# Graph network layer on one core: the node stage unrolled, with deeper loads, relu in place and the second table cleared by SyncE

**Profiler page.** One profiled execution on the slowest core, in us unless ns is written; L12 is line 12 of the kernel. 1 busy time (PEld: TensorE's weight loads), 2 busy tenths in 40 slices (PEclk: granted clock), 3 DMA queues, 4 the chain that ended last, 5 costly groups with the idle time before them and its releaser, 6 DMA issues.

```text
span 2767.9 us, 44319 instructions
## 1 busy us (share of the span) xinstructions
PE 2263.1 (82%) x11396; PEld 1771.0 (64%) x11396; DVE 1762.7 (64%) x4487; ACT 1637.4 (59%) x2694; POOL 2042.4 (74%) x1601
## 2 busy tenths in 40 slices
PE   5888878878888888888888888888888888888736
PEld 4666666666667666666766666666676666666523
DVE  5566656656666766766666666666666667666546
ACT  5756556556556556656666566565565566566345
POOL 0277777788888888888888888888888888888720
PEclk9988888988888888888888888888888888888868
DMA  7877666666666666666666666666666666665563
GB/s 249 242 137 131 138 131 131 137 124 123 123 122 124 124 124 124 123 122 123 125 123 124 121 123 125 123 123 123 122 124 124 123 124 122 123 125 111 93 190 123
DMA packets 253163, 364.43 MB, mean 132 GB/s; under 512 B 65616, under 2 KB 167312, under 8 KB 253136
## 3 DMA queue, kind: packets, MB, share of 16 engines
q0 software_dynamic: 153504, 218.99, 46.6%
q1 hardware_dynamic: 97696, 138.11, 17.3%
q10 hardware_dynamic: 1936, 7.01, 0.6%
HBM read 234.32 MB, written 129.64 MB: 131 GB/s over the span
## 4 chain that ended last, share of the span: by engine, by line
issue 37%; POOL 28%; PE 13%; DMA 11%; ACT 5%; DVE 3%; POOLq 1%; SPq 1%; ACTq 0%; DVEq 0%
POOL agg L516 15%; POOL work L496 13%; DMA agg<-work,target 7%; PE z3a L805 3%; PE z L757 3%; PE z3b L805 2%; DMA work<-env_d 2%; PE z2a L770 1%; DMA work<-hn_tab,dst_c 1%; DMA x_sb<-x 1%; ACT L579 1%; ACT work L646 1%; PE z2b L770 1%; ACT work L579 1%; PE cps L793 1%
## 5 line engine op out<-in xcount | busy, mean ns | idle before, releaser
L516 POOL DMA_INDIRECT agg<-work,target x784 | 1244.9, 1588 | 258.4 <-issue 231.1
L496 POOL DMA_INDIRECT work<-hn_tab,dst_c x784 | 782.9, 999 | 316.6 <-issue 234.9
L770 PE MATMUL z2a<-a_p,w_p 64*128 64x512 f32 x588 | 241.5, 527 | 373.7 <-DVE a_p L1005 369.9
L805 PE MATMUL z3a<-a_p,f_p 128*128 128x512 f32 x1176 | 481.3, 557 | 0.0
L992 DVE TENSOR_TENSOR target<-is_dup,src_c 128x8 int32<-128x8 f32 x98 | 16.4, 167 | 620.8 <-DMA agg<-work,target 620.8
L805 PEld LDWEIGHTS z3a<-a_p,f_p 128*128 128x128 f32 x1176 | 288.0, 252 | 190.0 <-issue 133.4
L770 PEld LDWEIGHTS z2a<-a_p,w_p 64*128 64x128 f32 x588 | 119.9, 234 | 421.1 <-DVE a_p L1005 389.9
L629 ACT ACTIVATE a_p<-z2a,b_sb 128x512 fp32r<-128x512 f32 x196 | 135.0, 689 | 372.9 <-PE z2a L770 372.3
L822 PE MATMUL wa<-f_p,a_p 128*128 128x256 f32 x2352 | 353.2, 296 | 0.0
L822 PE MATMUL wb<-f_p,a_p 128*128 128x256 f32 x2352 | 351.7, 295 | 0.0
L805 PE MATMUL z3b<-a_p,f_p 128*128 128x512 f32 x1176 | 313.6, 403 | 0.0
(11 more groups left out here) (166 smaller groups left out, 4040.7 us busy)
## 6 DMA issues: line engine op xcount, KB each, us to landing
src_r_all<-src_rows SPq DMA_DIRECT2D x196, 256.0 KB
work<-dist SPq DMA_DIRECT2D x196, 128.0 KB
work<-env_d SPq DMA_DIRECT2D x196, 128.0 KB
work<-agg SPq DMA_DIRECT2D x20, 640.0 KB, 5.2
work<-hn_tab,dst_c POOLq DMA_INDIRECT x784, 3.7
agg<-work,target POOLq DMA_INDIRECT x784, 4.0
x_sb<-x SPq DMA_DIRECT2D x10, 640.0 KB, 6.2
agg<-own SPq DMA_DIRECT2D x10, 640.0 KB, 4.4
```

Source lines behind the costliest of these rows:

```text
L496: pool.indirect_dma_start(out=hn_g[q][j // 2][:, (j % 2) * HID:(j % 2 + 1) * HID], out_offset=None, in_=hn_tab, in_offset=bass.IndirectOff ...
L516: pool.indirect_dma_start(out=agg[i], out_offset=bass.IndirectOffsetOnAxis(ap=target[q][:, j:j + 1], axis=0), in_=summed[q][j // 2][:, (j ...
L770: i = nc.tensor.matmul(z2[m][:], w23_p[wi][part, m * P:(m + 1) * P], a1_p[q][ai][part, :], start=term == 0, stop=term == 2)
L805: i = nc.tensor.matmul(z3[m][:], f2_p[wi][:, kk, m * P:(m + 1) * P], a2_p[c1][ai][:, kk, :], start=kk + term == 0, stop=kk + term == 3)
```

**Starting point.**

| | before |
|---|---|
| median of 3 runs | 2772.41 us (2770.73 to 2772.49) |
| profiled execution, its own time | 2769.81 us |
| span in the profile | 2767.9 us |
| PE busy | 2263.1 us (82%) |
| DVE busy | 1762.7 us (64%) |
| ACT busy | 1637.4 us (59%) |
| POOL busy | 2042.4 us (74%) |
| mean granted TensorE clock | 0.851 |
| first, second, third fortieth of the span (69 us each), DMA | 249, 242, 137 GB/s |
| moved in the first 110 us | 28.10 MB |

**Task.**

```python
h = jnp.maximum(_layernorm(x, axis=-1), 0.0)          # 6250 nodes x 256
# gnn layer on h; 100000 edges, row = src, col = dst, d = edge_weight
env = 0.5 * (jnp.cos(d * jnp.pi / CUTOFF) + 1.0) * (d < CUTOFF)
rbf = jnp.exp(-0.5 * ((d[:, None] - centers) / (jnp.abs(widths) + EPS_W)) ** 2)
r = rbf * env[:, None]
r = _silu(r @ rbf_w1 + rbf_b1) @ rbf_w2 + rbf_b2
W = _silu(r @ filt_w1 + filt_b1)
W = _silu(W @ filt_w2 + filt_b2) @ filt_w3 + filt_b3
msg = (h[col] @ node_w + node_b) * W
agg = segment_sum(msg, row, num_segments=N)
g = h + agg
out = layernorm(g) * ln_g + ln_b
return x + out * sigmoid(out @ gate_w + gate_b)
```

**Modification.** The node stage's loop is written out. x has six buffers, and the first group is loaded in five parts, each with a semaphore. The relu writes onto x in its own buffer, so a load of x now waits for the transposes and the store of the group six before. Relu, transposes, columns and products hand over by tile or by bank, not by group. The bias of two tiles goes into PSUM in one matmul; the fifth tile gets its bias in the VectorE addition that takes it out of PSUM. The stores of hn go out from SP in place of ScalarE, the last group's in three parts. Envelope, small weights and the first chunks' basis (distances, squares, exponentials, first matmul) stand inside the ten groups. All ten clears of agg1 and the clears of the two dump rows go out from SP behind the last store of hn; GpSimd issues none.

```diff
+            def load_x(g):
+                slot = g % X_SLOTS
+                if g >= X_SLOTS:
+                    sp.wait_ge(t_ready, 3 * (g - X_SLOTS + 1))
+                    sp.wait_ge(h_out[slot], 16)
+                sp.dma_start(xh[slot], x_v[g]).then_inc(x_in[slot], 16)
...
+            for t in range(G_T):
+                sp.dma_start(xh[0][:, t, :], x_v[0][:, t, :]).then_inc(x0_in[t], 16)
+            load_x(1)
+            load_x(2)
+            sp.dma_start(dist_c, dist.rearrange("(p c) -> p c", p=P)).then_inc(dist_in, 16)
+            load_x(3)
+            weights()
+            load_x(4)
+            load_x(5)
+            for g in range(N_GROUPS):
+                sp.wait_ge(h_ready, G_T * (g + 1))
+                sp.dma_start(agg_v[0][g], xh[g % X_SLOTS]).then_inc(h_out[g % X_SLOTS], 16)
+                if g >= 2:
+                    store_hn(g - 2)
+                    if g + 4 < N_GROUPS:
+                        load_x(g + 4)
+                if g == 5:
+                    sp.wait_ge(env_ok, 1)
+                    sp.dma_start(env_d.rearrange("(p c) -> p c", p=P), ev[0]).then_inc(env_out, 16)
+                if g == 6:
+                    sp.wait_ge(env_out, 16)
+                    for s in range(2):
+                        distances(s, s)
+                if g == 8:
                     for q in range(2):
                         dst_of(q, 0, q)
                         src_of(q, q)
...
+            store_hn(N_GROUPS - 2)
+            store_last_hn()
+            sp.wait_ge(p_step, 4)
+            for a in agg:
+                sp.dma_start(a[DUMP:T_ROWS, :], zeros[:, 0, :]).then_inc(zeroed, 16)
+            for a in agg_v[1:]:
+                for g in range(N_GROUPS):
+                    sp.dma_start(a[g], zeros).then_inc(zeroed, 16)
...
             for s in range(2, 4):
                 distances(s, s % 2)
...
             sp.wait_ge(zeroed, 16 * (N_TAB + (N_TAB - 1) * N_GROUPS))
...
-            N_EARLY = N_GROUPS * 4 // 10
-            for g in range(N_EARLY):
-                pool.wait_ge(h_ready, g + 1)
-                clear(g)
-
             for i in range(SLOTS):
-                pool.wait_ge(hn_free[i], 16 * (SLOT_USES[i] + 1))
+                pool.wait_ge(hn_free[i], 16 * HN_USES[i])
+            pool.wait_ge(hn_last, 48)
...
             for s in range(2):
                 superchunk(s, s // 2, s % 2)
-            for g in range(N_EARLY, N_GROUPS):
-                clear(g)
...
+            first_weights()
+            for g in range(N_GROUPS):
+                if g == N_GROUPS - 2:
+                    act.wait_ge(v_small, 9)
+                    squares(0, 0)
+                    exps(0)
+                normed(g)
+                if g >= 2:
+                    take_hn(g - 2)
+                take_columns(g)
...
+            def to_h_columns(g):
+                h = xh[g % X_SLOTS]
+                for b, bank in enumerate((z1, z2[0], z2[1])):
+                    pe.wait_ge(h_ready, G_T * g + min(2 * b + 2, G_T))
+                    wait_past(pe, hT_ready, 3 * (g - 1) + b + 1)
+                    for t in range(2 * b, min(2 * b + 2, G_T)):
+                        for k in range(2):
+                            at = ((t - 2 * b) * 2 + k) * P
+                            i = nc.tensor.transpose(bank[:, at:at + P], h[:, t, k * P:(k + 1) * P], ident[:])
+                    i.then_inc(t_ready, 1)
+
+            def node_products(g):
+                for b, bank in enumerate((z3[0], z3[1], wps[0])):
+                    pe.wait_ge(hT_ready, 3 * g + b + 1)
+                    if b < 2:
+                        wait_past(pe, hnA_ready, 2 * (g - 1) + b + 1)
+                        both = bias_parts[:, 1:2, :].to_broadcast([96, 2, HID])
+                        nc.tensor.matmul(bank[:].rearrange("p (a n) -> p a n", a=2), ones_bf[:], both, start=True, stop=False)
...
+            for g in range(1, N_GROUPS + 1):
+                if g < N_GROUPS:
+                    to_h_columns(g)
+                if g == 6:
+                    fuse()
+                if g == N_GROUPS:
+                    layer1(0, 0)
+                node_products(g - 1)
...
+            for g in range(N_GROUPS):
+                node_norm(g)
+                if g == 0:
+                    biases()
+                if g == 2:
+                    phase()
+                if g == 4:
+                    envelope()
+                if g == 6:
+                    small_weights()
+                if g >= 2:
+                    take_hn(g - 2)
+            for s in range(2):
+                basis(s, s)
+            for g in range(N_GROUPS - 2, N_GROUPS):
+                take_hn(g)
```

More of the change, by code:

```diff
@@ L156, in groups @@
             return [t[:, at + i * G_LEN:at + (i + 1) * G_LEN].rearrange("p (t h) -> p t h", t=G_T) for i in range(first, first + n)]
-        xg = groups(x_sb, 0)
+        X_SLOTS = 6
+        xh = groups(own, 0) + groups(x_sb, 0)
         hT = groups(work, 0)
         og = groups(work, SLOTS)
-        hg = groups(own, 0)
         zeros = groups(own, SLOTS, 1)[0]
@@ L180, in build @@
         st6 = sb("st6", [P, 2 * G_T, 6])
-        st2 = [sb(f"st2{i}", [P, G_T, 2]) for i in range(SLOTS)]
         var_e = sb("var_e", [P, 2 * G_T])
@@ L188, in build @@
         f_shift = sb("f_shift", [P, N_GROUPS * G_T])
-        rstd = [sb(f"rstd{i}", [P, G_T]) for i in range(SLOTS)]
-        shift = [sb(f"shift{i}", [P, G_T]) for i in range(SLOTS)]
+        nb_bc = sb("nb_bc", [P, HID])
         src_r = [src_r_all[:, i * SUPER:(i + 1) * SUPER] for i in range(2)]
@@ L220, in build @@
         sp_pass = sem("sp_pass")
-        ve_pass = sem("ve_pass")
         p_const = sem("p_const")
-        x_in = [sem(f"x_in{i}") for i in range(SLOTS)]
+        x_in = [sem(f"x_in{i}") for i in range(X_SLOTS)]
+        x0_in = [sem(f"x0_in{i}") for i in range(G_T)]
+        nb_in = sem("nb_in")
         hn_free = [sem(f"hn_free{i}") for i in range(SLOTS)]
-        h_out = [sem(f"h_out{i}") for i in range(SLOTS)]
+        h_out = [sem(f"h_out{i}") for i in range(X_SLOTS)]
+        hn_last = sem("hn_last")
         zeroed = sem("zeroed")
@@ L241, in build @@
         np_ready = sem("np_ready")
-        hn_ready = sem("hn_ready")
+        hnA_ready = sem("hnA_ready")
+        hnV_ready = sem("hnV_ready")
         agg0_in = [sem(f"agg0_in{i}") for i in range(FA_SLOTS)]
@@ L292, in build @@
         N_WTS = 18
-        SLOT_USES = [len(range(i, N_GROUPS, SLOTS)) for i in range(SLOTS)]
-        LN_STEPS = 14
+        HN_USES = [len(range(i, N_GROUPS - 1, SLOTS)) for i in range(SLOTS)]
+        H_USES = [len(range(i, N_GROUPS, X_SLOTS)) for i in range(X_SLOTS)]
         BATCHES = ((0,), (1, 2), (3, 4), (5, 6), (7, 8), (9,))
@@ L314, in wait_past @@
                 engine.wait_ge(semaphore, n)
[L316 to L324, removed]
         def yT_banks(g):
             return ((z1, z2[0]), (wps[1], cps[0]))[g % 2]
-        def before(n, slot, d):
-            return n + (slot - d) // SLOTS, (slot - d) % SLOTS
         def edge_loop(eng, step, extra):
@@ new lines, in store_hn, with store_last_hn @@
+            def store_hn(g):
+                sp.wait_ge(hnA_ready, 2 * (g + 1))
+                sp.wait_ge(hnV_ready, g + 1)
+                sp.dma_start(hn_v[g], og[g % SLOTS]).then_inc(hn_free[g % SLOTS], 16)
+            def store_last_hn():
+                g = N_GROUPS - 1
+                for b in range(3):
+                    if b < 2:
+                        sp.wait_ge(hnA_ready, 2 * g + b + 1)
+                    else:
+                        sp.wait_ge(hnV_ready, g + 1)
+                    part = slice(2 * b, min(2 * b + 2, G_T))
+                    sp.dma_start(hn_v[g][:, part, :], og[g % SLOTS][:, part, :]).then_inc(hn_last, 16)
@@ L437, in _ @@
                 distances(s, s % 2)
-            sp.wait_ge(h_ready, N_GROUPS)
-            sp.wait_ge(env_out, 16)
+            sp.wait_ge(t_ready, 3 * N_GROUPS)
             sp.wait_ge(zeroed, 16 * (N_TAB + (N_TAB - 1) * N_GROUPS))
-            for i in range(SLOTS):
-                sp.wait_ge(h_out[i], 16 * SLOT_USES[i])
+            for i in range(X_SLOTS):
+                sp.wait_ge(h_out[i], 16 * H_USES[i])
             for g in range(N_GROUPS - 1):
@@ L510, in scatter @@
                     pool.wait_ge(zeroed, 16 * (N_TAB + (N_TAB - 1) * N_GROUPS))
-                    for i2 in range(SLOTS):
-                        pool.wait_ge(h_out[i2], 16 * SLOT_USES[i2])
+                    for i2 in range(X_SLOTS):
+                        pool.wait_ge(h_out[i2], 16 * H_USES[i2])
                 wait_past(pool, scat[i], (s * per + j // N_TAB) * 16)
@@ L552, in _ @@
         def _(act):
[L553 to L561, removed]
             def first_weights():
@@ L566, in first_weights @@
                 act.dma_start(nw_sb[:], node_w.rearrange("(k p) n -> p k n", p=P)).then_inc(bias_in, 16)
+                act.dma_start(nb_bc[:], row(node_b)).then_inc(nb_in, 16)
```

(160 more changed lines are left out.)

**Estimate beforehand.** GpSimd's gathers and scatters were taken to set the pace: first gather 21 us earlier, ScalarE stalled for distances until about 107, first scatter at 131 instead of 146.39, a gain of 15 us, giving 2757 us, range 2740 to 2767.

**Effect.** About level: a run takes 0.39% more time than it did.

The changed kernel takes 2781.64 us (median of 11 runs, 2778.03 to 2794.41) against 2772.41 us (2768.92 to 2775.34). The ratio is 1.0039, 95% interval 1.0027 to 1.005: 9 us slower. The profiled execution took 2780.11 us, its span is 2778.3 us (before 2767.9).

What follows compares the result with a forecast made beforehand.

Steps and rivals of the forecast that it cites:

- GpSimd's pace makes the edge stage, so that the first scatter decides: Long edge stage: GpSimd issues gathers and scatters in turn, hardly waiting; the gain is how much earlier than 146.39 scatters start.
- the loads stand behind the clears and ScalarE stalls for them: First edge step: distances of chunks 2 and 3 queue behind ten clears on SP; ScalarE stalls until about 107.
- They land near 107: SP's queue: distances of chunks 2 and 3 land near 107 behind the clears; first sum and first scatter at 131.
- The start of the clears, about 82 in the forecast: End of node stage: clears queue behind the last hn store at about 82; first gather at 85, 21 us earlier.
- The drain of the clears, 22 us in the forecast: SP's queue after the node stage: ten clears, 6.6 MB, take 22 us at 295 GB/s.
- without the loads behind the clears the second pass of GpSimd would start near 112 and the time be 2740: Edge stage, faster case: if distances do not stand behind the clears, GpSimd's second pass starts near 112, time 2740.
- removing the four early clears and shortening the rounds would add up: Node stage: loses its load, norm, relu round trip and four 0.66 MB clears, shortening to 86 us at 295 GB/s.
- The strongest way to a slower time: Engines' coupling holds node stage at 95 us, clears take 30; first scatter at 149, time 2775; slower 0.04.
- the stage behind stays as it is: After the first scatter: the stage behind it and the tail stay as they are, so only the earlier scatter counts.

**Why the prediction was wrong.**

The change made the kernel 0.39% slower (9 us), where 2757 us, 15 us faster, had been forecast, with a chance of 0.04 for slower. The main cause is the place of the clears: all ten clears of the second table, 6.6 MB, are issued by SP ahead of the loads of distances and envelopes of superchunks 2 and 3, and ScalarE needs those loads inside its first edge step. It stood still for 33.46 us, and the first scatter, from which GpSimd paces the rest of the kernel, went from 146.39 to 165.44. With the loads issued ahead of the clears and nothing else altered, the changed kernel took 2764.43 us, 0.23% below the kernel before; with the clears given back to GpSimd, as they were in the kernel before, it took 2765.75 us; with only the clears moved in the old kernel, it took 2781.82 us, as slow as the whole change.

- **That GpSimd's pace makes the edge stage, so that the first scatter decides: right.** Its shift of 19.05 us was still 9.84 us at the last scatter. A first scatter back at 145.35 brought the time back under that of before.
- **That the loads stand behind the clears and ScalarE stalls for them: right in mechanism.** From ScalarE's squares of those distances to its first sum of messages 23 us were reckoned; with the loads first, 21 us passed (109.47 to 130.60), with the clears first 23 us (141.08 to 164.49). The Trainium skill, in "DMA: Bandwidth & Descriptors", Queues, rings and completion order, says that on each DMA engine descriptors are consumed in ring order; the traces agree, since exchanging the order of the two sets of transfers moved the second squares from 141.08 to 109.47.
- **Step that failed: "They land near 107".** The forecast let the clears start at 82 and drain in 22 us, the loads land behind them at 107, and the first sum and the first scatter follow at 131. The squares that need the loads ran at 138.60 and 141.08, over 30 us later. Two terms of that sum were too small, the start by 18 us and the drain by 14.
  - *The start of the clears, about 82 in the forecast, was 100.38.* The forecast took the node stage as bound by traffic at 295 GB/s and put the first gather at 85; it came at 101.71. From 60 to 90 us the DMA share was 0.57, where it had been 0.83 before. Traffic was not the limit of the rewritten stage: with the dump rows and four clears put back into it, its first gather came at 101.65, no later. The groups wait on each other: VectorE takes a tile out of PSUM between two norms, and the next norm, relu and transposes wait for it. With that tile taken by ScalarE the first gather came 3.5 us earlier. The other 13 us of the miss were not tried; in the trace VectorE is held another 7 us in group 6 by the small weights, and ScalarE spends 4 us on the first squares and exponentials ahead of group 8. One such wait of VectorE for TensorE, in the changed kernel:

```profile
79.56 0.42 DVE L935 TENSOR_TENSOR work<-wa,nb_bc 128x256 f32<-128x256 f32 x1 [4.83 <-PE wa L746]
```

  - *The drain of the clears, 22 us in the forecast, was 36.* The forecast gave the clears all 295 GB/s, but the first sixteen gathers run at the same time on the same engines. From 101 to 136 us the DMA share was 1.00 with 267 GB/s for both. What gathers take of the engines could be read before the change, in windows of the kernel before (length, busy us by engine, granted clock, DMA share, GB/s):

```profile
107.00:126.60 19.60, 18.82 (x74) 13.01 (x73) 8.96 (x29) 16.90 (x26) 15.03 (x16) 0.77 0.90 112
126.60:140.00 13.40, 12.62 (x67) 9.48 (x67) 13.21 (x23) 10.38 (x19) 3.28 (x7) 1.00 0.84 324
```

The first is almost all gathers: they kept the engines busy to 0.90 while moving only 112 GB/s. The second is six clears. An estimate from these two rows gives the gathers 17.6 us of full engine time and 6.8 MB of clears, dump rows included, another 17.6 us, 35 us together against 36 measured. The Trainium skill, in "DMA: Bandwidth & Descriptors", Queues, rings and completion order, says that each engine takes turns between the queues that have work for it. The trace agrees as far as both queues were served from 100 to 140 us, SP's with 57.8% of the engines' time and GpSimd's with 40.8%.

- **That without the loads behind the clears the second pass of GpSimd would start near 112 and the time be 2740: wrong, through the same two terms.** With the loads ahead of the clears the first sum came at 130.60, but GpSimd's next gather only at 144.09, because its index load waits until all clears have landed, and the time was 2764.43 us.
- **That removing the four early clears and shortening the rounds would add up: wrong.** Moving the clears alone gave the old node stage 4.8 us (first gather 101.88 against 106.67); the rewritten stage with the clears back in it gave 5.0 us (101.65); both together gave 5.0 us (101.71).
- **The strongest way to a slower time, which was given at 2775 us, was the right one and too weak:** it had the node stage end at 95 us and the drain take 30.
- **That the stage behind stays as it is: wrong by 9.2 us, in the kernel's favour.** From first to last scatter the kernel before took 2501.64 us, the changed one 2492.43. Most of it is the gather's own length on GpSimd, 999 ns before and 990 ns after, 6.6 us over 784 gathers.

The profile's rows of that gather, before and after (busy us, mean ns, then idle time before it):

```profile
L496 POOL DMA_INDIRECT work<-hn_tab,dst_c x784 | 782.9, 999 | 316.6 <-issue 234.9
```

```profile
L503 POOL DMA_INDIRECT work<-hn_tab,dst_c x784 | 776.3, 990 | 373.5 <-issue 232.7
```

**What to carry to other kernels.**

Background traffic such as clears belongs behind every load that an engine needs soon, in the queue and in the program; look for the next consumer of whatever is issued after a bulk transfer, and reckon the bulk at the rate that is left beside the other queues' work. That rate is reckoned in the engines' time and not in bytes: here sixteen gathers moved 2.1 of 10.5 MB and took 40.8% of it. Before taking traffic out of a stage, look whether the stage is bound by it. The old node stage, at a DMA share of 0.83, started its gathers 4.8 us earlier without its clears; the rewritten one, at 0.57 with engines that wait on each other, started them no earlier without them. Where one engine issues without a pause from its start to the end, a shift of its start carries through: here 9.84 of 19.05 us did, and what came back was mostly gathers that took less time each.

**What the runs showed of the hardware beyond that.**

An indirect gather took GpSimd about 1% longer in the two kernels where GpSimd itself issues the clears: 999 ns in the kernel before and 1002 with the clears put back into the changed kernel, against 990 in the changed one, 990 with the loads moved ahead, 994 with ScalarE taking the fifth tile and 991 with only the clears moved in the old kernel. Each is the mean of 784 gathers in one profiled execution. From first to last scatter the first two took 2501.6 and 2502.9 us, the others 2492.4, 2494.7, 2498.8 and 2495.8. This fits that the kernel with the clears back on GpSimd (first scatter at 140.60, 2765.75 us) was no faster than the one with the loads moved ahead (145.35, 2764.43 us). What in the issue of the clears makes later gathers longer was not tried, and the cause stays open.
